# Two-layer graph attention on one core: longer stages for TensorE's row turning, the codes' transfer moved ahead of one adjacency quarter, x loaded ahead of the third quarter

## The chip, the cores and the metric

The kernel runs on one core of one Trainium2 chip. The time is the device time of one execution in microseconds (us). Runs of the kernel before gave 1479.1 us as the median of three, from 1478.78 to 1481.27.

## The reference, cut to what matters

x is 8192 x 128, adj is a symmetric 0/1 matrix of 8192 x 8192 in int32. Two layers of graph attention follow each other, each with a residual and a layer norm:

```
h = x @ W.T + b_W
e = (h @ a1)[:, None] + (h @ a2)[None, :] + b_a ;  e = where(e > 0, e, 0.2 * e)
x = layernorm(x + softmax(where(adj > 0, e, -9e15), axis=1) @ h)
H = x @ W_fc + b_fc
s = (H @ w[:d])[:, None] + (H @ w[d:])[None, :] + b_att
x = layernorm(x + softmax(where(adj > 0, s, -1e9), axis=1) @ H)
```

## The kernel before, in words

**Tiles.** The 8192 rows are 64 tiles of 128. Because exp of a sum is a product, attention over a tile is a matrix product of 0/1 masks with weights that are made once. In the first layer each edge is either above or below the bend of the leaky ReLU, so there are two masks for each tile (pos and neg) and two sets of weights. For each tile TensorE runs 128 matmuls of 258 columns (`multiply`, L1256, its loop at L1263); TensorE's order of the 64 blocks of columns is a fixed list of positions 0 to 63.

**From adjacency to masks (first layer).** For tile t:

- SyncE (SP) asks for the adjacency rows in four quarters of 1 MB (`feed`, L321). A quarter has one buffer, so its next load waits until ScalarE has turned it into flags.
- ScalarE (ACT) turns each quarter into flags (`make_present`, L471) and makes the signs of quarters 2 and 3 (`make_signs`, L481). Signs of a tile wait for the codes of the tile before, since they share a buffer.
- VectorE (DVE) makes the branch of quarters 0 and 1 (L733), joins it with the flags (L742, L750) and packs four quarters into codes (`make_codes`, L754; L759, L764).
- SP asks for a DMA transpose of the codes into `words` (`turn_words`, L329), which waits for the codes, and later stores the words in HBM for the second layer (`store_words`, L338).
- DVE unpacks the words into two masks (`make_masks`, L849; the helper's line is L838).

**From sums to the next layer's features.** ACT scales TensorE's sums into `acc` (L502, L503); DVE folds them, adds the residual, takes mean and variance (`fold_tile`, L885 to L899); GpSimd makes the inverse deviation (L1162, L1164); DVE normalises (`normalise`, L905). TensorE then turns the 128 x 128 result (`transpose_x1`, L1270, the instruction at L1272), ACT copies it (`copy_x1T`, L506, L508), TensorE multiplies it by W_fc (`make_h1`, L1274, L1278), and DVE finishes it (`finish_h1`, L908).

**The order.** Everything is ordered by hand. SP, ACT, DVE and TensorE each have a function `iteration(n)`:

- DVE, iteration n: masks of tile n+1, high edges and codes of n+2, fold of n-1, branch of n+3, `finish_h1` of n-2, normalise n-1, low edges of n+3.
- ACT, iteration n: copies of tile n-1's sums, copy of the turned row block of n-2, flags 0 and 1 of n+3, signs 2, flags 2, signs 3, flags 3 of n+3.
- SP, iteration n > 2: store words n+1, feed quarters 0 and 1 of n+4, turn words n+2, feed quarters 2 and 3.
- TensorE, iteration n: the 128 matmuls of tile n, and between two of them, at positions given by `at`, the turning of tile n-2 and its product with W_fc. TensorE takes its instructions in order, so when the normalised block isn't there at that position, TensorE stands. The table `STAGES` (L1285) says which `at` holds for which tiles, and a later position leaves DVE more time.

**Start.** SP loads x in 16 chunks of 256 KB (`load_x`, L307, L309) with the first tile's four quarters between them (L314). TensorE turns and multiplies the chunks, ACT copies (L459, L463), DVE takes the scores (L701, L705) and the maxima (L710). Among these copies ACT makes the flags of tile 0's quarters.

The second layer (from 1016 us on) reads the stored words and has matmuls of one mask alone (`multiply1`, L1378, L1357).

Of the kernel before, what the change touches and what calls it, by code (L numbers as in the profile page):

```python
# [38 lines left out]
def build_two_layer_gat(nc, x, adj, w0, w0t, b0_col, b0, a12, ba, w1, b1, watt, packer, eye, out):  # L39
# [14 lines left out]
    TILES = N // P  # L54
# [10 lines left out]
    CHUNKS = N // XC  # L65
# [30 lines left out]
    with ctx:  # L96
# [209 lines left out]
        def _(sp):  # L306
            def load_x(first, last):  # L307
                for c in range(first, last):
                    sp.dma_start(x_in[:, c].rearrange("p (k e) d -> p k (e d)", e=2), x_chunks[c]).then_inc(  # L309
                        x_in_landed[c], 16)  # L310

            load_x(0, 6)
            for q in range(QUARTERS):
                sp.dma_start(adj_in[:, q, :], adj_v[0, 0, :, q, :]).then_inc(adj_landed[q], 16)  # L314
                load_x(6 + 4 * q, min(10 + 4 * q, CHUNKS))
            sp.dma_start(ba_sb[:, :], ba.to_broadcast([P, 1])).then_inc(bias_in, 16)
            for dst, src in ((w1_sb[:, :], w1), (b1_row[:, :], b1.to_broadcast([P, D])),
                             (wdst_row[:, :], watt[:, D:2 * D].to_broadcast([P, D]))):
# [2 lines left out]
            def feed(q, n, u=0):  # L321
                sp.wait_ge(present_made, 4 * (2 * u + n - 1) + q + 1)
                sp.dma_start(adj_in[:, q, :], adj_v[n % 2, ds(u + n // 2, 1), :, q, :].rearrange(
                    "o p c -> p (o c)")).then_inc(adj_landed[q], 16)
# [4 lines left out]
            def turn_words(n, u=0):  # L329
                t, b = 2 * u + n, n % 2  # L330
                sp.wait_ge(codes_made, t + 1)
                if n >= 2:
                    sp.wait_ge(masks_made, t - 1)
                    sp.wait_ge(words_stored[b], 16 * (u + n // 2))
                sp.sem_inc(sp_passed, 1)
                sp.dma_start_transpose(words[:, b], codes[:, b, :].bitcast(U16)).then_inc(words_turned[b], 16)

            def store_words(n, u=0):  # L338
                t, b = 2 * u + n, n % 2
                sp.wait_ge(words_turned[b], 16 * (u + n // 2 + 1))  # L340
                sp.dma_start(row(words_dram, t), words[:, b].rearrange("p k i -> p (k i)")).then_inc(
                    words_stored[b], 16)
# [17 lines left out]
            def iteration(n, u=0, fed=True, turned=True, stored=True):  # L360
                if stored:
                    store_words(n + 1, u)
                if n <= 2:
                    turn_words(n + 2, u)
                if fed:
                    feed(0, n + 4, u)
                    feed(1, n + 4, u)
                if turned and n > 2:
                    turn_words(n + 2, u)
                if fed:  # L370
                    feed(2, n + 4, u)
                    feed(3, n + 4, u)

            for t in range(1, 5):
                iteration(t)
            with sp.Fori(0, (TILES - 10) // 2) as u:
                for k in range(2):
                    iteration(k + 5, u)
            iteration(TILES - 5)
            for t in range(TILES - 4, TILES - 2):  # L380
                iteration(t, fed=False)
# [62 lines left out]
        def _(act):  # L444
# [10 lines left out]
            def copy_xT(c):  # L455
                act.wait_ge(xT_done, c + 1)
                if c >= XBUFS:
                    act.wait_ge(h_done, c - XBUFS + 1)
                nc.scalar.copy(xT_sb[:, c % XBUFS, :], xT_ps[c % len(xT_ps)]).then_inc(xT_copied, 1)  # L459

            def copy_h(c):
                act.wait_ge(s12_made, c + 1)
                nc.scalar.copy(h_all[:, c * XT:(c + 1) * XT, :].rearrange("p (n k) d -> p n k d", n=2),  # L463
                               h_ps(c % 2)[:, :, :, 0:D]).then_inc(h_out_act, 1)
# [6 lines left out]
            def make_present(q, n, u=0):  # L471
                t = 2 * u + n
                act.wait_ge(adj_landed[q], 16 * t + 16)
                if n:
                    act.wait_ge(edges_low if q < 2 else edges_high, t)
                act.sem_inc(act_passed, 1)

                nc.scalar.activation(present[:, q, :].bitcast(FLAG), adj_in[:, q, :], ACT.Sigmoid,  # L478
                                     bias=sig_bias[:, 0:1], scale=64.0, saturate=False).then_inc(present_made, 1)
# [9 lines left out]
            for c in range(CHUNKS + 3):  # L489
                if c < CHUNKS:  # L490
                    copy_xT(c)
                if c >= 3 and c - 3 not in h_on_dve:
                    copy_h(c - 3)
                if c in (6, 10, 14):
                    make_present(c // 4 - 1, 0)
            nc.scalar.activation(veps[:, :], sig_bias[:, 0:1], ACT.Exp)
            def copy_acc(n, u=0):
                t, b = 2 * u + n, n % 2
# [715 lines left out]
        def _(pe):  # L1214
# [65 lines left out]
            def turn_top(nth):  # L1280
# [1 line left out]
                nc.tensor.transpose(top_ps, top[:, 2:3].to_broadcast([P, P]), eye_sb[:, :]).then_inc(max1_out, 1)  # L1282


            STAGES = ((5, 13, (50, 63)), (13, 21, (36, 58)), (21, 29, (20, 42)), (29, 37, (12, 32)),  # L1285
                      (37, TILES - 3, (6, 24)))

            def iteration(n, u=0, at=(6, 24)):
                t, b = 2 * u + n, n % 2
                jobs = []  # L1290
                if n == 2:
                    jobs.append((52, lambda: transpose_x1(0, 0)))
                if n == 3:
                    jobs += [(16, lambda: make_h1(0, older=False)), (36, lambda: transpose_x1(1, 1)),
                             (58, lambda: make_h1(1))]
                if n >= 4:
                    jobs += [(at[0], lambda: transpose_x1(t - 2, b)), (at[1], lambda: make_h1(t - 2))]
                if n == TILES - 3:
                    jobs.append((46, lambda: turn_top(1)))
                if n == TILES - 1:  # L1300
                    jobs += [(46, lambda: transpose_x1(t - 1, 1 - b)), (56, lambda: make_h1(t - 1))]
                multiply(t, b, jobs)
# [37 lines left out]
            iteration(4, at=(44, 62))  # L1340
            for begin, end, at in STAGES:
                with pe.Fori((begin - 5) // 2, (end - 5) // 2) as u:
# [79 lines left out]
```

## Time and profile before

| | us |
|---|---|
| runs shown, median (lowest, highest) | 1479.1 (1478.78, 1481.27) |
| profiled execution, its own time | 1477.28 |
| profiled execution, span from the first to the last instruction | 1475.7 |
| TensorE (PE) busy | 1439.8 |
| VectorE (DVE) busy | 1227.0 |
| ScalarE (ACT) busy | 895.1 |

The span is the time between the first and the last instruction that the trace holds; 1.6 us of the profiled execution lie around it. "Busy" is the time in which an engine had an instruction running. A row of the page or of the trace names an engine, a line of the kernel (L1272), the operation and its tiles; a number in square brackets is the idle time ahead of it on its engine, and behind the arrow stands what ended it.

### The profile page before, as it was taken

How to read it: one execution, taken by the hardware profiler on the slowest of the kernel's cores; microseconds unless marked ns; L12 is line 12 of the kernel's file. 1: busy time of each engine (PE TensorE's matmuls, PEld its weight loads, DVE VectorE, ACT ScalarE, POOL GpSimd, SP SyncE). 2: the span in 40 equal slices, each digit the busy share in tenths (PEclk: the TensorE clock that was granted, in tenths of full speed). 3: DMA queues.
4: the chain of work that ended last, by engine and by line, in shares of the span. 5: the costliest groups of instructions: out<-in, count | busy, mean ns of one | idle time of the engine just before them, and what ended most of it. 6: DMA issues, size and time to landing. Idle time of an engine off the chain costs nothing.

```text
span 1475.7 us, 36595 instructions
## 1 busy us (share of the span) xinstructions
PE 1439.8 (98%) x12888; PEld 1266.3 (86%) x12888; DVE 1227.0 (83%) x2794; ACT 895.1 (61%) x772; POOL 365.8 (25%) x517
## 2 busy tenths in 40 slices
PE   8689999999999999999999999999999999999998
PEld 7668888888888888888888888888888888888887
DVE  5998888888988899899888888988777777777775
ACT  6998898888888898888888888862000000000000
POOL 0003242433334243333433333332111111111111
PEclk9889999999999999999999999999999999999999
DMA  8479999999999999999999999961211211112110
GB/s 327 138 247 362 346 342 345 337 341 325 360 335 348 348 344 354 331 352 358 335 345 346 334 329 352 326 162 48 65 55 55 60 55 53 55 58 56 53 53 25
DMA packets 160260, 349.07 MB, mean 237 GB/s; under 512 B 78464, under 2 KB 108032, under 8 KB 127456
## 3 DMA queue, kind: packets, MB, share of 16 engines
q1 hardware_dynamic: 154592, 335.78, 70.5%
q0 software_dynamic: 5056, 12.46, 2.2%
q10 hardware_dynamic: 576, 0.33, 0.1%
q8 instruction: 25, 0.41, 0.1%
q14 instruction: 11, 0.09, 0.0%
HBM read 302.38 MB, written 29.36 MB: 225 GB/s over the span
## 4 chain that ended last, share of the span: by engine, by line
PE 67%; DVE 14%; DMA 9%; issue 3%; POOL 2%; ACT 2%; DVEq 0%; SPq 0%; POOLq 0%; ACTq 0%
PE psum L1263 35%; PE psum L1357 30%; DMA words<-codes 9%; DVE masks L838 5%; DVE edges L759 2%; DVE edges L750 2%; POOL veps L1162 2%; PE psum L1318 1%; DVE codes L764 1%; ACT present L478 1%; POOL rstd L1164 1%; PE psum L1278 1%; DVE edges L742 0%; DVE scratch L885 0%; ACT edges L486 0%
## 5 line engine op out<-in xcount | busy, mean ns | idle before, releaser
L1263 PE MATMUL psum<-wts_neg,masks 128*128 128x258 f16 x3968 | 880.6, 273 | 1.1 <-DVE masks L838 1.1
L1263 PE MATMUL psum<-wts_pos,masks 128*128 128x258 f16 x3968 | 880.7, 272 | 0.0
L478 ACT ACTIVATE present<-adj_in,sig_bias 128x2048 fp8e3<-128x2048 int32 x256 | 504.2, 1993 | 0.5 <-DMA adj_in<-in_adj 0.5
L1263 PEld LDWEIGHTS psum<-wts_neg,masks 128*128 128x128 fp8e4 x3968 | 385.9, 97 | 52.2 <-issue 1.6
L1263 PEld LDWEIGHTS psum<-wts_pos,masks 128*128 128x128 fp8e4 x3968 | 386.7, 97 | 49.5
L1357 PE MATMUL psum<-s_row,masks 128*128 128x258 f16 x3584 | 411.1, 273 | 0.3 <-DVE masks L838 0.3
L1162 POOL TENSOR_TENSOR veps<-mv,eps 128x1 f32<-128x1 f32 x128 | 152.2, 1189 | 991.5 <-DVE mv L899 991.5
L1357 PEld LDWEIGHTS psum<-s_row,masks 128*128 128x128 fp8e4 x3584 | 349.1, 97 | 51.9 <-issue 0.5
L838 DVE TENSOR_SCALAR masks<-words 128x1024 uint16<-128x1024 uint16 x768 | 282.3, 436 | 64.3 <-DMA words<-codes 46.6
L486 ACT ACTIVATE edges<-s_row,neg_thr 128x2048 int8<-128x2048 f32 x128 | 255.2, 1994 | 97.2 <-DVE codes L764 96.9
L676 ACT ACTIVATE acc<-psum,scale_first 128x258 f32<-128x258 f32 x64 | 30.4, 477 | 414.6 <-PE psum L1357 373.4
L733 DVE TENSOR_SCALAR edges<-s_row,thr 128x4096 uint8<-128x4096 f32 x64 | 150.5, 2351 | 0.0
L905 DVE TENSOR_SCALAR scratch<-scratch,mv,rstd 128x128 f32<-128x128 f32 x128 | 44.7, 349 | 73.3 <-POOL rstd L1164 70.7
L759 DVE SCALAR_TENSOR_TENSOR edges<-edges 128x1024 uint32<-128x1024 uint32 x64 | 79.2, 1238 | 6.6
L1047 DVE SCALAR_TENSOR_TENSOR words<-present 128x1024 uint16<-128x1024 uint16 x64 | 78.4, 1225 | 3.9 <-issue 0.3
L750 DVE SCALAR_TENSOR_TENSOR edges<-edges,present 128x1024 uint32<-128x1024 uint32 x64 | 77.8, 1215 | 0.8 <-ACT edges L486 0.8
L742 DVE TENSOR_TENSOR edges<-present,edges 128x1024 uint32<-128x1024 uint32 x64 | 78.0, 1219 | 0.1
L1164 POOL TENSOR_TENSOR rstd<-veps,minus_half 128x1 f32<-128x1 f32 x128 | 72.8, 569 | 10.0
L1357 PE MATMUL psum<-wts_neg,masks 128*128 128x258 f16 x512 | 67.3, 273 | 0.0
L1357 PEld LDWEIGHTS psum<-wts_neg,masks 128*128 128x128 fp8e4 x512 | 49.9, 98 | 7.3
L895 DVE SCALAR_TENSOR_TENSOR scratch<-guarded,rden,x_res 128x128 f32<-128x128 f32 x128 | 45.0, 352 | 7.3
L890 DVE SCALAR_TENSOR_TENSOR guarded<-mean_row,iszero,scratch 128x129 f32<-128x129 f32 x128 | 45.4, 354 | 4.6
(150 smaller groups left out, 954.5 us busy)
## 6 DMA issues: line engine op xcount, KB each, us to landing
adj_in<-in_adj SPq DMA_DIRECT2D x256, 1024.0 KB, 7.3
words_dram<-words SPq DMA_DIRECT2D x64, 256.0 KB, 6.6
present<-words_dram SPq DMA_DIRECT2D x64, 256.0 KB, 2.6
xh_dram<-scratch POOLq DMA_DIRECT2D x64, 128.0 KB, 5.0
wts_pos<-in_x SPq DMA_DIRECT2D x16, 256.0 KB, 9.5
x_res<-xh_dram SPq DMA_DIRECT2D x64, 64.0 KB, 1.8
out<-scratch SPq DMA_DIRECT2D x64, 64.0 KB, 1.6
x_res<-in_x POOLq DMA_DIRECT2D x62, 64.0 KB, 5.4
```

The source lines that it names most:

```text
L478: nc.scalar.activation(present[:, q, :].bitcast(FLAG), adj_in[:, q, :], ACT.Sigmoid, bias=sig_bias[:, 0:1], scale=64.0, saturate=False).th ...
L486: nc.scalar.activation(edges[:, q, :].bitcast(I8), s2_row[:, q * CH:(q + 1) * CH], ACT.Sign, bias=neg_thr[:, ds(t, 1)]).then_inc(signs_mad ...
L733: nc.vector.tensor_scalar(edges[:, 0:2, :].rearrange("p q c -> p (q c)"), s2_row[:, 0:2 * CH], thr[:, ds(t, 1)], NEG_BYTE, ALU.is_gt, ALU. ...
L742: nc.vector.tensor_tensor(to, present[:, 0:2, :].rearrange("p q c -> p (q c)").bitcast(U32), to, ALU.bitwise_and).then_inc(edges_low, 1)
L750: nc.vector.scalar_tensor_tensor(to, to, POS_BITS, present[:, 2:4, :].rearrange("p q c -> p (q c)").bitcast(U32), ALU.bitwise_xor, ALU.bit ...
L759: nc.vector.scalar_tensor_tensor(of[:, 0], of[:, 1], 2, of[:, 0], ALU.logical_shift_left, ALU.bitwise_or).then_inc(pairs_made, 1)
L838: return nc.vector.tensor_scalar(dst[:, QK * q:QK * (q + 1)].rearrange("p k i -> p (k i)").bitcast(U16), src.rearrange("p k i -> p (k i)") ...
L1047: nc.vector.scalar_tensor_tensor(flat, words_in[:, b, :], 1, words_in[:, b, :], ALU.logical_shift_right, ALU.bitwise_or).then_inc(any_made, 1)
L1162: nc.gpsimd.tensor_tensor(veps[:, :], mv[:, b, 1:2], eps[:, :], ALU.add).then_inc(veps_s, 1)
L1164: nc.gpsimd.tensor_tensor(rstd[:, b:b + 1], veps[:, :], minus_half[:, :], ALU.pow).then_inc(done, 1)
L1263: last = nc.tensor.matmul(acc_ps[b][kind][:, 0:COLS], stationary(masks[:, b, kind], j), wts[:, j, :], start=(n == 0), stop=(n == TILES - 1))
L1357: done = nc.tensor.matmul(to[:, 0:COLS], stationary(mask, j), wts[:, j, :], start=(j == GJ * first), stop=(j == GJ * last + GJ - 1))
```

## The change

Three edits.

1. `STAGES`: the stage with positions (50, 63) now holds for tiles 5 to 20 instead of 5 to 12, (36, 58) for 21 to 36 instead of 13 to 20, (20, 42) for 37 to 48 instead of 21 to 28, and the last, (6, 24), for 49 to 60 instead of 37 to 60. The stage (12, 32) is gone. The first number is the position of the turning, the second that of the product with W_fc.
2. SP's iteration asks for the codes' transpose ahead of quarter 1 instead of behind it, for all n > 2.
3. The start loads the last two chunks of x ahead of quarter 2 of tile 0, and ACT makes that quarter's flags at c = 17, behind the copy of the last turned chunk, instead of at c = 14.

```diff
             for q in range(QUARTERS):
                 sp.dma_start(adj_in[:, q, :], adj_v[0, 0, :, q, :]).then_inc(adj_landed[q], 16)
-                load_x(6 + 4 * q, min(10 + 4 * q, CHUNKS))
+                load_x(6 + 4 * q, 10 + 4 * q if q == 0 else CHUNKS if q == 1 else 0)
...
                 if fed:
                     feed(0, n + 4, u)
-                    feed(1, n + 4, u)
                 if turned and n > 2:
                     turn_words(n + 2, u)
                 if fed:
+                    feed(1, n + 4, u)
                     feed(2, n + 4, u)
                     feed(3, n + 4, u)
...
-                if c in (6, 10, 14):
-                    make_present(c // 4 - 1, 0)
+                if c in (6, 10, 17):
+                    make_present((6, 10, 17).index(c), 0)
...
-            STAGES = ((5, 13, (50, 63)), (13, 21, (36, 58)), (21, 29, (20, 42)), (29, 37, (12, 32)),
-                      (37, TILES - 3, (6, 24)))
+            STAGES = ((5, 21, (50, 63)), (21, 37, (36, 58)), (37, 49, (20, 42)), (49, TILES - 3, (6, 24)))
```

## Rows read from the trace of the kernel before

**Rows 1.** The page, its head and part 1: busy us, share, instructions.

```profile
span 1475.7 us, 36595 instructions
PE 1439.8 (98%) x12888; PEld 1266.3 (86%) x12888; DVE 1227.0 (83%) x2794; ACT 895.1 (61%) x772; POOL 365.8 (25%) x517
```

**Rows 2.** Windows: stretch, its us, each engine's busy us, clock, DMA share, GB/s.

```profile
300.00:400.00 100.00, 97.33 (x883) 85.78 (x881) 87.27 (x179) 85.76 (x63) 35.04 (x42) 1.00 1.06 340
600.00:800.00 200.00, 200.00 (x1818) 177.11 (x1817) 178.18 (x367) 175.29 (x127) 70.32 (x84) 1.00 1.04 345
1050.00:1475.00 425.00, 419.50 (x3754) 365.39 (x3751) 313.37 (x891) 28.14 (x59) 45.26 (x122) 1.00 0.19 53
```

**Rows 3.** Waits of PE, whole span: us in total, times, longest us.

```profile
PE psum L1272 <- DVE scratch L905: 4.4, 5, 2.4
PE psum L1263 <- DVE masks L838: 1.1, 3, 0.4
```

**Rows 4.** Timeline of PE, L1272 (start us, us, instruction), in tiles 5, 21, 35, 36, 37, 62.

```profile
163.22 0.27 PE L1272 MATMUL psum<-eye_sb,scratch 128*128 128x128 f32 x1
...
392.55 0.33 PE L1272 MATMUL psum<-eye_sb,scratch 128*128 128x128 f32 x1 [2.36 <-DVE scratch L905]
...
593.43 0.27 PE L1272 MATMUL psum<-eye_sb,scratch 128*128 128x128 f32 x1
607.86 0.27 PE L1272 MATMUL psum<-eye_sb,scratch 128*128 128x128 f32 x1
620.96 0.27 PE L1272 MATMUL psum<-eye_sb,scratch 128*128 128x128 f32 x1
...
981.81 0.27 PE L1272 MATMUL psum<-eye_sb,scratch 128*128 128x128 f32 x1
```

**Rows 5.** Waits of DVE and of ACT, 100 to 950 us.

```profile
DVE masks L838 <- DMA words<-codes: 46.6, 33, 3.0
ACT edges L486 <- DVE codes L764: 95.5, 60, 3.7
```

**Rows 6.** Timeline of DVE: two codes that follow each other with no wait between.

```profile
399.77 0.69 DVE L764 SCALAR_TENSOR_TENSOR codes<-edges 128x512 uint32<-128x512 uint32 x1
...
413.52 0.69 DVE L764 SCALAR_TENSOR_TENSOR codes<-edges 128x512 uint32<-128x512 uint32 x1
```

**Rows 7.** Timeline of SP's queue: quarters 0 and 1, then the turn of tile 13.

```profile
252.93 2.22 SPq L323 DMA_DIRECT2D adj_in<-in_adj  x2
255.49 4.87 SPq L336 DMA_TRANSPOSE words<-codes  x1
```

**Rows 8.** By line: landing of quarter 1 (issued at 254.8), of the turn (255.5).

```profile
DMA to landing us min/median/max: 9.5/9.5/9.5
...
DMA to landing us min/median/max: 9.8/9.8/9.8
```

**Rows 9.** Timelines of DVE and of ACT: who uses these two transfers.

```profile
265.41 2.78 DVE L838 TENSOR_SCALAR masks<-words 128x1024 uint16<-128x1024 uint16 x8 [2.75 <-DMA words<-codes]
...
265.18 3.90 ACT L478 ACTIVATE present<-adj_in,sig_bias 128x2048 fp8e3<-128x2048 int32 x2
```

**Rows 10.** Windows of 2 us around one transpose.

```profile
416.00:418.00 2.00, 2.00 (x21) 1.76 (x19) 1.81 (x4) 2.00 (x2) 0.95 (x1) 1.00 1.02 390
...
420.00:422.00 2.00, 2.00 (x20) 1.78 (x19) 1.48 (x2) 2.00 (x2) 1.79 (x4) 1.00 0.10 28
```

**Rows 11.** Timeline of DVE, the normalise of tiles 3, 19 and 35.

```profile
160.62 0.35 DVE L905 TENSOR_SCALAR scratch<-scratch,mv,rstd 128x128 f32<-128x128 f32 x1 [0.19 <-POOL rstd L1164]
...
392.15 0.34 DVE L905 TENSOR_SCALAR scratch<-scratch,mv,rstd 128x128 f32<-128x128 f32 x1
...
619.74 0.35 DVE L905 TENSOR_SCALAR scratch<-scratch,mv,rstd 128x128 f32<-128x128 f32 x1
```

**Rows 12.** Timeline of ACT at the start: quarter 2's flags, the last copy.

```profile
27.62 2.02 ACT L478 ACTIVATE present<-adj_in,sig_bias 128x2048 fp8e3<-128x2048 int32 x1
...
31.78 0.59 ACT L463 COPY wts_neg<-psum 128x512 f32<-128x512 f32 x1 [1.66 <-DVE s L701]
```

## The prediction

> **What bounds the kernel now.** I read the page's busy times first, then the windows by stage, then TensorE's waits, then the timelines of the places where it waits. TensorE is busy for 1439.8 of 1475.7 us [rows 1], and from 600 to 800 us it is busy for all 200 [rows 2]: there nothing but its own work counts. The second layer is as full, 419.5 of 425 us [rows 2], with a few us of closing work on DVE behind it. So the change, which adds and takes away no TensorE work, can win only what TensorE loses between 108 us, where the plain tiles begin, and 1016 us. From 300 to 400 us it is busy for 97.33 of 100 [rows 2]: something is lost there. The list of waits names it: 4.4 us at the row turning (L1272) for DVE's normalise, five times, up to 2.4, and 1.1 us at the first matmul of a tile for its masks, three times [rows 3].
>
> The loss is larger than these waits, and the starts of L1272 measure it. A tile without any wait takes 14.43 us (593.43 to 607.86 in [rows 4], as in most neighbouring tiles; 64 positions). From tile 36 to 37 the turning moves from position 12 to 6 and the distance is 13.10 [rows 4], so a position is worth 1.33/6 = 0.222 us. From 163.22 (tile 5, position 50) to 981.81 (tile 62, position 6) are 818.6 us [rows 4]. Without loss it would be 57 x 14.43 - 44 x 0.222 = 822.5 - 9.8 = 812.7 us. **5.9 us are lost**, the largest piece of it, 2.36 idle, at tile 21, the first of the stage (20, 42) [rows 4]; the rest in smaller pieces up to tile 38, most of them at the first turning of a stage too.
>
> **Why it is lost.** Each stage wants DVE's normalise earlier within TensorE's tile. From (50) to (6) that is 44 x 0.222 = 9.8 us, which DVE must have gained over TensorE by tile 37. At tile 5 it had 163.22 - 160.97 = 2.3 us in hand [rows 4, 11]. So it must win 7.5 us in 32 tiles, 0.23 a tile. What it really does: from tile 3 to 19 its normalise comes every (392.15 - 160.62)/16 = 14.47 us, slower than TensorE; from 19 to 35 every (619.74 - 392.15)/16 = 14.22 us [rows 11]. Where it doesn't win the time, TensorE stands until it has it.
>
> And why is DVE slow: its loop without any wait takes 413.52 - 399.77 = 13.75 us [rows 6], 0.68 less than TensorE's tile. But it waits for the turned words 33 times, 46.6 us between 100 and 950 [rows 5], 0.8 us a tile, which uses all of it. The words are late since their transpose is queued behind two quarters: quarter 1 issued at 254.8 lands at 264.3, the turn issued at 255.5 lands at 265.3 [rows 8], and DVE starts on it at 265.41 after 2.75 us idle [rows 9].
>
> **Part 1, the turn one quarter earlier.** In a full queue a quarter of 1.05 MB at the 390 GB/s of a window without a transpose [rows 10] takes 2.7 us. With one quarter less ahead, the words of [rows 8] land at 262.6 and DVE's wait of 2.75 falls to about 0. The waits in general are at most 3.0 us [rows 5], so nearly all of them fit into 2.7. Gain for DVE: between 0 (if the landing isn't a matter of the queue) and the whole 0.8 us a tile. I take most of it, as the row of the longest kind is just covered. It is no gain for the span by itself; it lets DVE run ahead at up to 0.68 us a tile until TensorE or the DMA holds it.
>
> What it costs: quarter 1 is now queued behind the transpose. If the queue does the same work in another order, it lands when the words did, 265.3. ACT needs it for its second set of flags at 265.18 + 1.9 = 267.1 [rows 9]. Margin 1.8 us, where it was 2.8. Behind that stands ACT's own idle time ahead of the signs, 95.5/60 = 1.6 us a tile [rows 5]. On SP, quarters 2 and 3 and the store of the words stand behind the turn as before. The transpose itself blocks everything: within 420 to 422 us the queues move 28 GB/s [rows 10], and the hole is some 3 us long with its edges. The price for ACT is from 0 to the case of the rival below; I take 0.
>
> The Trainium skill (Advanced Engine Details and Errata, X-Bar Transpose) says that transposing DMAs on trn2 are as fast as regular ones, at 350 to 400 GB/s. By that the 256 KB of codes would take an estimated 0.7 us, and quarter 1 would lose far less by going behind them; the trace does not agree, with 28 GB/s over 2 us.
>
> **Part 2, longer stages.** The wins that TensorE's stages ask for are now: position 36 at tile 21 instead of 13, 20 at tile 37 instead of 21, 6 at tile 49 instead of 37. In DVE's terms: 14 x 0.222 = 3.1 us less 2.3 in hand = 0.8 us by tile 21; 6.7 - 2.3 = 4.4 us by tile 37; 7.5 us by tile 49. In tiles that is 0.05, 0.14 and 0.17 us each, against 0.68 that DVE could win. A late position could also hold ACT, which copies the turned block in order ahead of two sets of flags: in (50) it gets it at 11.3 us into the tile, its flags 0 and 1 are done at 15.1, and by the order of ACT's and DVE's iterations (flags 3 some 7.6 us later, then edges, codes, fold, branch) the normalise then can't be sooner than some 4 us into its TensorE tile. Tile 21 wants it at 8.0, so this ceiling does no harm. One loop less on TensorE: from tile 36 to 37, where a loop ends, the distance shows no loss, so 0.
>
> Sum of parts 1 and 2: between 0 and 5.9 us, with 0.5 left for odd late words and the last step of 14 positions: **5.4 us**.
>
> **Part 3, the start.** ACT's flags of quarter 2 (27.62, 2.0 us) stood ahead of the last turned chunk's copy; now the copy goes first, up to 1.9 us earlier. But the next thing ACT does is the copy at 31.78, after 1.66 us idle, for DVE's scores [rows 12], and DVE at that point was busy without a gap, so nothing moves up. The flags need 2.0 us and fit in front of 31.78, if the quarter has landed by 29.8; it had landed by 27.62, and two chunks of 0.26 MB more in front are 1.3 us. From -1.7 (if DVE's order gave way) to +1 (if quarter 2 came late); I take 0.
>
> **The sum.** 1477.28 - 5.4 = 1471.9 us for the profiled execution; it lies 1.8 us under the median of the runs shown, so **1479.1 - 5.4 = 1473.7 us**. The tail follows TensorE, its waits at 1016 us (0.8) stay.
>
> **The rivals.**
>
> *A: the stages alone work (1477.0).* The turn is late for another reason than the quarter ahead, and DVE keeps its paces. Speaks for it: the wait for words alternates, many tiles have none. Against: [rows 8], where quarter 1 and the turn land 1.0 us apart. Then: masks late as now 0.7; tile 21's turning free of loss at 163.2 + 16 x 14.43 - 3.1 = 391.0 (391.7 with the 0.7), the normalise at 392.5, 0.8 lost; tile 37 at 618.3 + 1.5 = 619.8 against 620.1, 0.3; tile 49, 12 tiles at 0.08 gained (mean pace 14.35) against 3.1 wanted, 2.1. Lost 3.9 instead of 5.9: 2.0 won, 1477.1.
>
> *B: the DMA is the bound behind the words (1476.4).* The queues move 345 GB/s as a mean [rows 2], 5.0 MB in 14.43 us, and in a stretch without a transpose 390 [rows 10]; with 3 us of hole a tile that is nearly full. If it can't give more, moving the turn helps once, by 2.7 us, and no pace is won. Against it: the 14.22 us over 16 tiles in [rows 11] had the same bytes. The skill (DMA: Bandwidth & Descriptors, Where 436 GB/s comes from) puts the limit of HBM transfers at about 358 GB/s; by that, an estimate, a tile could not go below 13.9 us, which would leave DVE 0.5 us a tile; the windows of 390 are above that figure.
>
> *C: quarter 1 comes too late and the kernel is slower (1486).* SP issues in order, and the turn's own issue took 4.87 us at 255.49 [rows 7] in a full queue. If quarter 1 is issued only at 260.4 and takes its 9.5 us, it lands at 269.9, 2.8 us after ACT wants it. ACT's loop is 14.43 - 1.6 = 12.8 us; it becomes the bound once the added wait is over 1.6 us as a mean of tiles. At 2.8 in every other tile the mean is 1.4, just under. At 0.12 us a tile above TensorE's 14.43, 57 tiles give 6.8 us: 1486. For it: the issue did take 4.87. Against: with one quarter less ahead the issue should block less.
>
> **How the numbers follow.** Forecast (1473.7, by itself 1471.8 to 1475.8) 0.60; A 0.15; B 0.13; C 0.12. The range of 8 in 10 leaves out most of C above and the upper bounds below: 1471.8 to 1479.6. What this measurement tells from no change is about 0.2%, 3 us: faster means under 1476.1. Faster: forecast 0.58 and a part of A and B, 0.06, together 0.64. Same: the rest of A and B and a small piece of forecast and C, 0.25. Slower: 0.11.
>
> **What would show it.** In the changed profile: DVE's wait for words under 15 us instead of 46.6; PE's wait at L1272 under 1.5 us instead of 4.4, none over 0.8; the distance from the turning of tile 5 to that of tile 62 at 813 to 814 us; no ACT wait for adjacency over 5 us in all; the codes' turn landing about 6.5 us after its issue; the 43 us before the first long matmuls unchanged within 0.5. Wrong would be: waits for words that stay above 35 us (A or B), ACT waiting at L478 for adj_in in most tiles (C), or the lost time found again at tiles 49 to 63.

## The result and the profile after

The changed kernel took 1471.55 us (median of 6 runs, 1471.31 to 1472.54); the kernel before 1479.86 us (median of 6 runs, 1478.66 to 1482.32; three of the six are the runs shown before the prediction). The ratio is 0.9943, with a 95% interval from 0.9930 to 0.9956: 8.3 us won. The forecast was 5.4 us won, 1473.7 us, and its range ended at 1471.8: the direction was right, the size too small and the time outside the range. The profiled execution of the changed kernel took 1471.31 us, where the prediction's sum for it had 1471.9.

The page of the changed kernel, its head and part 1, answers to [rows 1]; TensorE's busy time is the same within 0.5 us, the span is 6.0 us shorter:

```profile
span 1469.7 us, 36594 instructions
PE 1439.3 (98%) x12888; PEld 1268.1 (86%) x12888; DVE 1228.2 (84%) x2794; ACT 895.0 (61%) x772; POOL 372.6 (25%) x517
```

Windows of the changed kernel, columns as in [rows 2]. From 300 to 400 us TensorE was busy for 97.33 us and is now busy for all 100:

```profile
300.00:400.00 100.00, 100.00 (x911) 88.65 (x909) 85.66 (x178) 87.64 (x64) 32.50 (x41) 1.00 1.00 343
600.00:800.00 200.00, 200.00 (x1819) 177.22 (x1817) 177.49 (x365) 176.16 (x128) 70.45 (x85) 1.00 1.01 345
```

TensorE's timeline at L1272 in the changed kernel, tiles 5, 21, 37, 49 and 62, answers to [rows 4]. No start has idle time in brackets any more, where tile 21 had 2.36 us:

```profile
163.10 0.27 PE L1272 MATMUL psum<-eye_sb,scratch 128*128 128x128 f32 x1
390.84 0.27 PE L1272 MATMUL psum<-eye_sb,scratch 128*128 128x128 f32 x1
...
618.14 0.27 PE L1272 MATMUL psum<-eye_sb,scratch 128*128 128x128 f32 x1
...
788.18 0.27 PE L1272 MATMUL psum<-eye_sb,scratch 128*128 128x128 f32 x1
...
975.83 0.27 PE L1272 MATMUL psum<-eye_sb,scratch 128*128 128x128 f32 x1
```

From the first to the last of these are 975.83 - 163.10 = **812.73 us**. The prediction had worked out 812.7 for a kernel without any loss here, and 818.59 was the distance before. So in the two profiles everything that TensorE lost between tile 5 and tile 62 is gone, 5.86 us, and that is the 6.0 us of the profiled executions but for 0.12 us in the start. (From the new stage table on, the lines of the changed kernel are one lower: L1317 is L1318 of before, L1356 is L1357.)

The waits of DVE and of ACT in the changed kernel, 100 to 950 us (us in total, times, longest), answer to [rows 5]:

```profile
DVE masks L838 <- DMA words<-codes: 26.3, 19, 4.6
DVE masks L838 <- PE psum L1263: 12.3, 13, 1.2
...
ACT rep L508 <- PE psum L1272: 85.9, 52, 2.0
ACT edges L486 <- DVE codes L764: 14.1, 20, 2.8
...
ACT present L478 <- DMA adj_in<-in_adj: 1.7, 4, 0.7
```

DVE waits for words 26.3 us instead of 46.6. ACT hardly waits for DVE's codes any more (14.1 instead of 95.5) and instead for TensorE's turned block, 85.9 us: DVE and ACT now run ahead of TensorE and are held by it. In the trace of before that wait was 12.9 us in this stretch. ACT's wait for adjacency is 1.7 us in all, so quarter 1, now behind the transpose, is nearly always there in time.

The turn's own rows, by line, from 110 to 950 us in the changed kernel (the issue's ns, min/median/max, then us from issue to landing). The kernel before had 5.0/7.7/9.8 us to landing:

```profile
L336 SPq DMA_TRANSPOSE words<-codes x59: 1237/1247/1637, 111.1 to 938.1; - x59
DMA to landing us min/median/max: 3.6/5.9/9.6
```

### The profile page after: what moved, and what is told of

Its sections match the earlier page's. It is cut to its first block, busy times and chain, and to the rows that moved or that the text cites. A ratio compares the mean times of both kernels' runs of the same rounds, so it can differ in the third digit from the quotient of the medians.

```text
span 1469.7 us, 36594 instructions
## 1 busy us (share of the span) xinstructions
PE 1439.3 (98%) x12888; PEld 1268.1 (86%) x12888; DVE 1228.2 (84%) x2794; ACT 895.0 (61%) x772; POOL 372.6 (25%) x517
## 3 DMA queue, kind: packets, MB, share of 16 engines
q1 hardware_dynamic: 154592, 335.78, 67.3%
## 4 chain that ended last, share of the span: by engine, by line
PE 89%; DVE 5%; ACT 2%; issue 1%; POOL 1%; DVEq 0%; ACTq 0%; POOLq 0%
PE psum L1263 58%; PE psum L1356 30%; PE psum L1278 1%; DVE masks L838 1%; ACT present L478 0%; ACT edges L486 0%; PE psum L1272 0%; POOL veps L1162 0%; DVE edges L759 0%; DVE edges L733 0%; DVE edges L750 0%; DVE wts_pos L287 0%; POOL rstd L1164 0%; ACT s_row L468 0%; DVE scratch L271 0%
## 5 line engine op out<-in xcount | busy, mean ns | idle before, releaser
L1356 PE MATMUL psum<-s_row,masks 128*128 128x258 f16 x3584 | 411.1, 273 | 0.3 <-DVE masks L838 0.3
L1356 PEld LDWEIGHTS psum<-s_row,masks 128*128 128x128 fp8e4 x3584 | 349.1, 97 | 51.8 <-issue 0.5
L838 DVE TENSOR_SCALAR masks<-words 128x1024 uint16<-128x1024 uint16 x768 | 283.9, 438 | 56.2 <-DMA words<-codes 26.3
L508 ACT COPY rep<-psum 128x128 f32<-128x128 f32 x64 | 16.9, 264 | 96.0 <-PE psum L1272 96.0
L1356 PE MATMUL psum<-wts_neg,masks 128*128 128x258 f16 x512 | 67.3, 273 | 0.0
L1356 PEld LDWEIGHTS psum<-wts_neg,masks 128*128 128x128 fp8e4 x512 | 50.0, 98 | 7.3
L1181 POOL TENSOR_TENSOR x_res<-x_res,b_row 128x128 f32<-128x128 f32 x64 | 41.5, 649 | 44.6 <-DMA x_res<-in_x 44.6
```

What stands on the lines that cost most here:

```text
L838: return nc.vector.tensor_scalar(dst[:, QK * q:QK * (q + 1)].rearrange("p k i -> p (k i)").bitcast(U16), src.rearrange("p k i -> p (k i)") ...
L1356: done = nc.tensor.matmul(to[:, 0:COLS], stationary(mask, j), wts[:, j, :], start=(j == GJ * first), stop=(j == GJ * last + GJ - 1))
```

## The experiments

Two theories stood against each other on the size. **V**: the loss at the stages' ends varies from execution to execution, and the one profiled before the prediction was better than the median. **W**: the remaining 2 to 3 us lie elsewhere, in the start, the second layer or around the span. And on the mechanism: which of the three edits carries the gain.

All distances below are from the start of L1272 in tile 5 to that in tile 62, and the loss is the distance less 812.7 us.

### The kernel before again

No edit.

> The kernel before, unchanged, to get a second profile of it and its spread. Theory V (the loss at the stage ends varies from execution to execution, and the one profiled was a lucky one): runs spread over 3 us or more, and in the new profile the distance from the turning of tile 5 to that of tile 62 is above 818.6 us by as much as its time is above 1477.3; time less (distance - 812.7) is 1471.4 in both profiles. Theory W (the 2.4 us between profile and median lie elsewhere: start, second layer, launch): that distance stays at 818.6 +- 0.5 whatever the time.

Measured: 1475.3 us in 12 runs, beside 1477.1 of the kernel before in 29 runs (1474.5 to 1482.1), ratio 0.9985 (0.9973 to 0.9997). The same kernel against itself thus comes out 0.15% apart; an interval of a comparison here is not to be read more finely than that. The profile of this execution, 1474.9 us: the start of L1272 in tiles 5 and 62.

```profile
164.74 0.27 PE L1272 MATMUL psum<-eye_sb,scratch 128*128 128x128 f32 x1
...
979.41 0.27 PE L1272 MATMUL psum<-eye_sb,scratch 128*128 128x128 f32 x1
```

Distance 814.67, loss 1.9 us, 4 us less than in the profile of before. V's first part holds (the loss varies). Two things that I expected of it don't. The loss is smaller here and not larger, so nothing yet says that the first profile was a lucky one. And the time less the loss is not the same in both: 1477.28 - 5.86 = 1471.42, but 1474.90 - 1.94 = 1472.96. These 1.5 us lie in the start, as W had it for a part: the turning of tile 5 begins at 164.74 instead of 163.22. From here on the start is a term of its own.

### The stages alone

```diff
-            STAGES = ((5, 13, (50, 63)), (13, 21, (36, 58)), (21, 29, (20, 42)), (29, 37, (12, 32)),
-                      (37, TILES - 3, (6, 24)))
+            STAGES = ((5, 21, (50, 63)), (21, 37, (36, 58)), (37, 49, (20, 42)), (49, TILES - 3, (6, 24)))
```

> Only the stage table is new. My rival A, worked out before: about 2 us won of the profile's 5.9, so ratio 0.9985, and the distance from tile 5 to 62 at 816.6 us, with DVE's wait for words still near 46 us. If the stages alone carry the gain: ratio 0.995 or less, distance under 814.

Measured: 1476.9 us, ratio 0.9997 (0.9986 to 1.0009): nothing that shows. A's 2 us (0.9985) lie just outside this interval, but inside the 0.15% by which the same kernel differs from itself, so the times alone don't exclude them. The distance is 982.35 - 164.56 = 817.8 us, inside what the kernel before shows by itself. The waits of TensorE (whole span) and of DVE (100 to 950) in this kernel:

```profile
PE psum L1272 <- DVE scratch L905: 4.0, 6, 1.3
```

```profile
DVE masks L838 <- DMA words<-codes: 47.4, 38, 3.3
```

TensorE still waits 4.0 us at the turning, as in [rows 3], in six places instead of five. In this trace five of them lie at tiles 21, 24, 38, 49 and 51: the loss moved to the first tiles of the stages as they now lie. This fits DVE's pace: a longer stage gives DVE more tiles in which to win time, but with 47.4 us of waiting for words DVE wins next to nothing per tile, and the last position asks for the same lead as before.

### The turn alone

```diff
                 if fed:
                     feed(0, n + 4, u)
-                    feed(1, n + 4, u)
                 if turned and n > 2:
                     turn_words(n + 2, u)
                 if fed:
+                    feed(1, n + 4, u)
                     feed(2, n + 4, u)
```

> Only the codes' transpose is asked for ahead of quarter 1. If the lead that DVE wins by it is enough for the short stages (it needs 0.23 us a tile, and the changed kernel's tiles 5 to 9 show it winning 0.6 a tile): distance 5 to 62 at 813 to 814 us, ratio 0.9945, as good as the whole change, and the stages don't matter. If the late positions of the stages are needed as well: distance 815 to 817, ratio 0.997.

Measured: 1472.3 us, ratio 0.9959 (0.9943 to 0.9974). The distance, and DVE's and ACT's waits from 100 to 950 us:

```profile
164.86 0.27 PE L1272 MATMUL psum<-eye_sb,scratch 128*128 128x128 f32 x1
...
977.59 0.27 PE L1272 MATMUL psum<-eye_sb,scratch 128*128 128x128 f32 x1
```

```profile
DVE masks L838 <- PE psum L1263: 34.9, 33, 1.2
...
DVE masks L838 <- DMA words<-codes: 8.4, 8, 2.7
...
ACT rep L508 <- PE psum L1272: 66.7, 54, 2.0
```

812.73 us: the loss is nil with the short stages too. Moving one line of SP's order does the whole of it. DVE waits for words 8.4 us, less than in the full change (26.3), and most of its waiting is now for TensorE. The longer stages even take away margin: behind tile 5 DVE's normalise is ready at least 2.24 us ahead of its turning with the turn alone (tile 22), and at least 1.29 us in the whole change (tile 49, the first of (6, 24)).

### The start alone

```diff
-                load_x(6 + 4 * q, min(10 + 4 * q, CHUNKS))
+                load_x(6 + 4 * q, 10 + 4 * q if q == 0 else CHUNKS if q == 1 else 0)
...
-                if c in (6, 10, 14):
-                    make_present(c // 4 - 1, 0)
+                if c in (6, 10, 17):
+                    make_present((6, 10, 17).index(c), 0)
```

> Only x's last chunks ahead of quarter 2 and its flags at c = 17. My step: nothing, ratio 1.000 within 0.0007, first long matmuls of the tiles (L1318) at 67.3 us as before. Theory W by the start: 1.5 to 2.5 us won, ratio 0.9985, and the spread of the runs gets smaller.

Measured: 1476.6 us, ratio 0.9991 (0.9979 to 1.0003), first shares (L1318) at 67.66 us; the seven profiles of the kernel before, below, have them at 67.3 to 68.3. No effect that can be told from none. W by the start (0.9985, and runs that spread less) is inside this interval as well; the runs still spread over 5.0 us, and the kernel without the start's part, in the section that follows, decides it.

### The whole change again, and without its start

> The changed kernel, unchanged, beside its parts on one chip. If the turn's place is the whole cause: time within 0.7 us of the turn-only kernel (1472.3 on another chip, where the kernel before had 1477.1), distance from the turning of tile 5 to tile 62 at 812.7 us again, spread of the runs under 2 us beyond what the start gives. If stages or start add to it: 1 us or more under the turn-only kernel.

Measured: 1472.1 us, ratio 0.9970 (0.9960 to 0.9981), distance 812.73.

The second kernel leaves out the diff of the start alone.

> The change without its part at the start. My step (start is nothing): same as the whole change within 0.7 us, first shares (L1318) at 67 to 69 us. Theory W by the start: 1 us or more slower than the whole change.

Measured: 1471.7 us, ratio 0.9968 (0.9958 to 0.9979), distance 812.73. The whole change, the change without its start and the turn alone have the same distance to 0.01 us; stages and start add nothing that shows. W by the start wanted the kernel without that part 1 us or more slower; it is 0.4 us faster, and that theory falls.

### Late positions for all tiles

```diff
-            STAGES = ((5, 21, (50, 63)), (21, 37, (36, 58)), (37, 49, (20, 42)), (49, TILES - 3, (6, 24)))
+            STAGES = ((5, TILES - 3, (50, 63)),)
```

> The changed kernel with positions (50, 63) for all tiles 5 to 60, so that the stages never come earlier. My ceiling (late turning holds ACT, and DVE's normalise settles some 4 us into its TensorE tile): no loss up to tile 60, then 2.4 us lost at the turning of tile 61, which is wanted at 1.3 us into the tile; about 2.4 us slower than the changed kernel. If the late position holds nothing: DVE runs on to its limit by TensorE's masks, no loss at 61, equal time. If it holds more than I worked out: waits at L1272 or L1263 inside the stage.

Measured: 1476.2 us, 4.1 above the changed kernel of the same session. TensorE's timeline in tiles 61 and 62, and the wait of ACT that is largest in total (100 to 950 us):

```profile
964.54 0.33 PE L1272 MATMUL psum<-eye_sb,scratch 128*128 128x128 f32 x1 [3.27 <-DVE scratch L905]
980.40 0.27 PE L1272 MATMUL psum<-eye_sb,scratch 128*128 128x128 f32 x1
```

```profile
ACT rep L508 <- PE psum L1272: 110.9, 55, 2.0
```

As the ceiling says: nothing lost inside the stage, and then a wait at tile 61, the first early position. Its size was 3.3 us and 4.7 in all instead of 2.4. The ceiling of 4 us into the tile is what DVE reaches at best (in the changed kernel's stage (50, 63) the trace has the normalise ready up to 7.4 us before it is wanted at 11.2, so at 3.8). At tile 61 it came at 3.3 + 1.3 = 4.6 us, and most of the rest was lost at the two positions that follow, with 0.46 us idle at L1278 and 0.33 at L1282.

DVE waits for words 47.6 us from 100 to 950 us in this kernel, as much as in the kernel before, and up to tile 60 TensorE loses nothing. So the sum of these waits is no measure of the loss by itself: here they only take up time that DVE is ahead. A late position thus costs nothing while it lasts and leaves a debt; stages are needed somewhere, their length isn't critical once DVE is fast.

### The turn ahead of quarter 0 too

```diff
-                if n <= 2:
-                    turn_words(n + 2, u)
-                if fed:
-                    feed(0, n + 4, u)
-                if turned and n > 2:
+                if turned:
                     turn_words(n + 2, u)
                 if fed:
+                    feed(0, n + 4, u)
                     feed(1, n + 4, u)
```

> The changed kernel with the turn asked for ahead of quarter 0 too. Theory Q (the turn's landing is the bytes queued ahead of it): the landing falls again, from a median of 5.9 us to about 4, and DVE's wait for words to under 5 us. TensorE has nothing left to win, so the same time within 1 us, unless quarter 0 now lands too late: it is asked for after the codes, some 2 us later than now, and ACT wants it first; then ACT's wait for adj_in grows from 1.7 us to 20 us or more and the codes come late, up to 1490 us. If the landing is not a matter of the queue: landing stays at 5.9.

Measured: 1472.2 us, ratio 0.9970 (0.9959 to 0.9981), distance 812.73. By line, 110 to 950 us, and the waits of DVE in that kernel (its lines are three lower):

```profile
L336 SPq DMA_TRANSPOSE words<-codes x59: 1232/1242/2484, 111.5 to 938.6; - x59
DMA to landing us min/median/max: 3.0/4.7/6.6
```

```profile
DVE masks L835 <- PE psum L1260: 20.0, 20, 1.2
DVE edges L747 <- ACT present L475: 12.4, 22, 0.7
```

The turn's median landing goes 7.7, 5.9, 4.7 us with two, one and no quarter of the same tile asked for ahead of it. The landings say why. When the turn is issued, 2.5 quarters on average are still in flight in the kernel before, 1.8 in the changed one and 1.3 here; and in all three the turn lands 1.0 to 1.1 us (median) behind the last transfer that SP had issued ahead of it. So its landing follows the queue. The Trainium skill (DMA: Bandwidth & Descriptors, Queues, rings and completion order) says that each DMA engine takes the descriptors of a queue in ring order; these three medians agree with that.

The landing is only a part of why no wait for words is left in DVE's list. SP takes its instructions in order, and quarter 0's load waits for ACT's flags. In the changed kernel the turn stands behind that load and was issued more than 1 us after its codes were done in 24 of 59 tiles between 110 and 950 us, up to 2.35 us; with the turn alone in 9, with late positions throughout in 47, in the kernel before and in this one in none. One such case in the changed kernel: ACT stands 2.03 us for the turned block and only then begins the flags, the codes are done at 594.57, and quarter 0 and the turn follow when the first flags are done:

```profile
593.12 0.27 ACT L508 COPY rep<-psum 128x128 f32<-128x128 f32 x1 [2.03 <-PE psum L1272]
593.33 3.90 ACT L478 ACTIVATE present<-adj_in,sig_bias 128x2048 fp8e3<-128x2048 int32 x2
...
593.88 0.69 DVE L764 SCALAR_TENSOR_TENSOR codes<-edges 128x512 uint32<-128x512 uint32 x1
...
595.50 0.33 SPq L323 DMA_DIRECT2D adj_in<-in_adj  x1
596.10 1.25 SPq L336 DMA_TRANSPOSE words<-codes  x1
```

This edit takes away the quarter ahead and the late issue together, and no run parts them. ACT's wait for adjacency stayed at 1.9 us; what shows instead is DVE waiting 12.4 us for flags, in pieces of 0.6. TensorE had nothing left to win, so the time is the same.

### TensorE kept busy in its early waits

```diff
+            def keep_busy(times):
+                for _ in range(times):
+                    nc.tensor.matmul(h1_ps[:, 0:D], ones[:, :], ones[:, :], start=True, stop=True)
+
+            pe.wait_ge(s2_copied, CHUNKS)
+            keep_busy(30)
             pe.wait_ge(masks_made, 1)
             for n in range(NG):
+                if n == 3:
+                    keep_busy(12)
...
                     if m == 0:
+                        keep_busy(6)
                         pe.wait_ge(masks_made, 2)
```

> The changed kernel with 30, 12 and 6 matmuls of 128 columns without use (their result is thrown away) where TensorE waits at 57.7, 74 and 82 us, to keep its granted clock up (0.70 of full between 58 and 75 us in the changed kernel). If TensorE's slow matmuls at 84 to 87.5 us (16 of them at twice the distance) are on the path: the turning of tile 5 starts 1 to 1.7 us sooner than 163.1 to 164.5, and a version faster than both. If VectorE bounds this stretch, as its waits at 87.5, 101.0 and 107.9 us say: clock up, same start of the tiles within 0.4 us, same time.

And the changed kernel beside it on the same chip:

> The changed kernel beside the one with useless matmuls, on the same chip: distance tile 5 to 62 at 812.7 us a fourth time, time 1471 to 1473; its gain over the kernel before differs from chip to chip only by what the kernel before loses there (8.3 us in the first measurement, 4.5 us on the last chip).

Measured: 1471.67 with the useless matmuls (ratio 0.9952, 0.9936 to 0.9969), 1471.51 without (0.9949, 0.9932 to 0.9966). Windows of the kernel without them, then of the one with them:

```profile
58.00:67.00 9.00, 0.00 (x0) 0.00 (x0) 9.00 (x15) 8.97 (x12) 0.00 (x0) 0.65 0.77 255
84.00:88.00 4.00, 4.00 (x22) 2.91 (x23) 4.00 (x4) 4.00 (x3) 0.00 (x0) 0.57 0.24 98
```

```profile
58.00:67.00 9.00, 7.99 (x70) 7.64 (x68) 9.00 (x16) 8.97 (x12) 0.00 (x0) 1.00 0.79 250
84.00:88.00 4.00, 3.79 (x36) 3.14 (x34) 4.00 (x4) 4.00 (x3) 0.06 (x1) 1.00 0.25 104
```

With the useless matmuls the granted clock from 58 to 67 us was 1.00, where all sixteen other profiles have 0.63 to 0.83; that much they do. Between 84 and 88 us it went from 0.57 to 1.00 and 36 matmuls ran where 22 had, but this isn't shown to be their work, as two of the three profiles of the changed kernel have 1.00 there without them. The first of them:

```profile
84.00:88.00 4.00, 3.67 (x34) 3.03 (x33) 4.00 (x4) 4.00 (x3) 2.36 (x2) 1.00 0.24 90
```

The turning of tile 5 starts at 163.10 us in that profile, at 163.09 in the one with a clock of 0.57, and at 163.16 with the useless matmuls. So the clock of this stretch, high or low, doesn't move the tiles. DVE is busy for all 4.00 us in each of them: it bounds this stretch, and a faster TensorE only waits longer. The kernel with useless matmuls beats the kernel before but not the changed one.

### More profiles of the kernel before

> One more profile of the kernel before, on another chip. Five profiled executions with the order of before's queue or of the change gave: time = (start of the turning in tile 5) + (distance from there to the turning of tile 62) + 495.4 us, within 0.2. Theory V: this holds again, and the distance, which was 818.6 and 814.7 in the two profiles of the kernel before, comes out anywhere from 814 to 822, and the time with it. Theory W: the sum misses by 1 us or more, so that the spread sits in the second layer or around the span.

> The same again, for a fourth distance of the kernel before. V: the sum holds; the distance differs from the others by more than 0.5 us although it is the same kernel and the same chip as the run ahead of it. W: same distance as the run ahead of it.

> A fifth profile of the kernel before, on a further chip, in search of an execution of 1478 us or more, as the first measurement's median was. V: time = start of tile 5's turning + distance to tile 62's + 495.45, within 0.1; for an execution of 1480 the distance is then 819.5 to 821.5, 7 to 9 us above 812.7. W: in such an execution the distance stays under 819 and the rest grows.

> The same again: V the sum holds, W it misses by 1 us or more.

> The same again: V the sum holds, W it misses by 1 us or more.

Each is one profiled execution. With the kernels that bear on it (start and distance from the rows of L1272; "rest" is the time less both; the last columns are DVE's wait for words from 100 to 950 us and TensorE's at L1272 in the whole span, in us; 0.8 of the latter lie behind tile 62). Not in the table are four further kernels with the turn ahead, as start, distance, rest: without the start's part 164.46, 812.73, 495.50; useless matmuls 163.16, 812.73, 495.44; late positions 162.92, 817.48, 495.53; turn first 163.59, 812.73, 495.85.

| execution | us | start, tile 5 | distance | loss | rest | words | L1272 |
|---|---|---|---|---|---|---|---|
| before, as predicted from | 1477.28 | 163.22 | 818.59 | 5.9 | 495.47 | 46.6 | 4.4 |
| before, again | 1474.90 | 164.74 | 814.67 | 1.9 | 495.49 | 42.4 | 1.7 |
| before, third | 1476.56 | 164.01 | 817.11 | 4.4 | 495.44 | 46.3 | 4.0 |
| before, fourth | 1475.99 | 163.90 | 816.64 | 3.9 | 495.45 | 43.6 | 3.0 |
| before, fifth | 1480.58 | 165.18 | 819.94 | 7.2 | 495.46 | 50.4 | 5.2 |
| before, sixth | 1482.22 | 164.34 | 822.42 | 9.7 | 495.46 | 51.7 | 6.8 |
| before, seventh | 1475.73 | 164.10 | 816.15 | 3.4 | 495.48 | 44.0 | 3.1 |
| stages alone | 1477.81 | 164.56 | 817.79 | 5.1 | 495.46 | 47.4 | 4.0 |
| start alone | 1475.82 | 164.25 | 816.09 | 3.4 | 495.48 | 45.7 | 3.4 |
| turn alone | 1473.08 | 164.86 | 812.73 | 0.0 | 495.49 | 8.4 | 0.8 |
| changed | 1471.31 | 163.10 | 812.73 | 0.0 | 495.48 | 26.3 | 0.8 |
| changed, again | 1471.72 | 163.49 | 812.73 | 0.0 | 495.50 | 24.6 | 0.8 |
| changed, third | 1471.29 | 163.09 | 812.74 | 0.0 | 495.46 | 24.2 | 0.8 |

**V holds, with the start as a second part of the spread.** The rest is the same to 0.06 us in all thirteen, and to 0.1 us in three of the four others; with the turn first it is 0.4 us longer, and I have no cause for that. The execution of the kernel before that took 1482.2 us lost 9.7 us between tile 5 and tile 62, the one of 1474.9 lost 1.9; in seven profiles of it the mean loss is 5.2 us. The start varies by 2.0 us in these seven. One condition of V was missed by a hair: the fourth distance should have differed from the others by more than 0.5 us and is 0.47 under the third. In these seven profiles DVE's waits for words are longer in the slower executions, from 42.4 to 51.7 us. TensorE's timeline in the execution of 1482.22 us, tiles 5, 21, 29, 30 and 62:

```profile
164.34 0.27 PE L1272 MATMUL psum<-eye_sb,scratch 128*128 128x128 f32 x1
393.80 0.47 PE L1272 MATMUL psum<-eye_sb,scratch 128*128 128x128 f32 x1 [3.53 <-DVE scratch L905]
...
509.96 0.33 PE L1272 MATMUL psum<-eye_sb,scratch 128*128 128x128 f32 x1 [0.78 <-DVE scratch L905]
526.09 0.33 PE L1272 MATMUL psum<-eye_sb,scratch 128*128 128x128 f32 x1 [1.48 <-DVE scratch L905]
...
986.76 0.27 PE L1272 MATMUL psum<-eye_sb,scratch 128*128 128x128 f32 x1
```

The largest piece is at tile 21, the step to (20, 42), as in [rows 4], only larger. That isn't so in every execution: in the fourth and the seventh profile tile 30, the second of the stage (12, 32), costs most, and in the third tiles 21 and 30 cost the same. The orders with the turn ahead show no loss in any profile but the one with late positions throughout. The 19 runs of the changed kernel spread little, from 1470.7 to 1473.4 us, where the kernel before went from 1473 to 1482.

## Why the prediction was right or wrong

**What bounds the kernel, and where the loss is: right.** The loss-free distance of 812.7 us, worked out from the pace of a tile and the price of a position, came out as 812.73 in every loss-free profile.

**Part 1, the turn: mechanism right, two terms mis-sized.** The landing fell by 1.8 us in the median, not 2.7. The edit takes one quarter from ahead of the turn, but at the turn's issue only 0.7 fewer were in flight on average (1.8 instead of 2.5). DVE's wait for words was to fall under 15 us; it is 26.3 in the changed kernel, 8.4 in the one with the turn alone. I had worked out that a late position holds ACT, for the normalise, and not what this does to the turn: in the stages with late positions ACT waits for the turned block (85.9 us), quarter 0's load waits for ACT's flags, and the turn stands behind that load on SP. From the stage (6, 24) on, behind 788 us, no wait for words is left in the changed kernel. The waits before cost nothing, as DVE is at least 1.29 us ahead at every turning from tile 5 on.

**The hole behind the transpose: the deepest kind taken for all.** The prediction takes from [rows 10] that each transpose leaves a hole of some 3 us, in its price for ACT and in rival B. In the same trace the emptiest window of 2 us between a turn's issue and its landing moves under 60 GB/s for 13 of the 59 turns between 110 and 950 us, and 126 GB/s in the median. Here are the median one, of the turn issued at 600.4 us, and the fullest one, of the turn issued at 857.4:

```profile
604.18:606.18 2.00, 2.00 (x20) 1.76 (x19) 1.68 (x5) 2.00 (x3) 1.81 (x3) 1.00 1.14 126
...
862.60:864.60 2.00, 2.00 (x20) 1.77 (x19) 1.78 (x4) 2.00 (x2) 1.83 (x4) 1.00 1.10 252
```

The prediction's own figures say the same: 345 GB/s over a tile of 14.43 us are 12.8 us at 390 GB/s, which leaves 1.7 us for the hole. So rival B had less ground than it was given.

**Quarter 1 behind the transpose: right.** ACT waits 1.7 us for adjacency; rival C is out. The turn's issue, 4.87 us in [rows 7], which was C's main support, blocks 1.64 us at most in the changed kernel, and 1.92 at most in its two other profiles.

**Part 2, the stages: nothing that shows.** I had summed parts 1 and 2 without dividing them, and rival A gave the stages alone 2.0 us. They bring 0.2 us, ratio 0.9997 (0.9986 to 1.0009), and with the turn ahead there is no loss left for them to save. What A probably had wrong is that it reckoned with mean paces of DVE (14.35 us a tile) from one execution, against single late words. In the trace of the stages alone the largest losses are of that kind: 1.11 us idle at tile 38 and 1.32 at tile 51, each in the second or third tile of a stage, when a late word takes the little lead there is. This was read from one trace and not tested.

**Part 3, the start: right in time.** ACT's copy that stood at 31.78 in [rows 12] stands at 31.74, though the flags of quarter 2 now begin at 28.60. One of its signs was wrong: the first long matmuls (L1307 of before) begin at 44.6 instead of 43.3 us, outside the 0.5 I gave. The sign was too narrow to say anything of the change: in the seven profiles of the kernel before they begin between 43.3 and 45.2, in the third of the changed kernel at 43.1. The shares behind them begin at 67.26 instead of 67.30, as they wait for DVE's masks.

**The sum: the step that failed.** The forecast lies 2.15 us above the measured median. A part is the 0.5 us of the 5.9 that I left over for odd late words, where nothing was left. The larger part is the step from the profile to the median: I put the 1.8 us between them down as an offset that stays in the changed kernel too. The changed kernel's median is 0.24 us above its profiled execution. The table says what the offset mostly was, more of the same loss. The six runs of the kernel before have no profiles, so this is worked out and not seen: their median is 1479.86, and with the table's rest of 495.46 and a start between 163.1 and 165.2 us an execution of that time loses 1479.86 - 495.46 - 812.73 - start = 6.5 to 8.6 us between tiles 5 and 62; the changed kernel loses none. So what is won depends on how much the kernel before loses in a session: 8.3 us in the first, 4.5 and 7.2 us in two others (1476.54 - 1472.07 and 1478.73 - 1471.51). The range's lower end, 1471.8, took the offset for fixed as well and missed the time by 0.25 us. The forecast for the profiled execution, 1471.9 us, which has no such step, was 0.6 us above the 1471.31 measured. Why one session has more late words than another stays open; the landings of the adjacency loads in the slowest profile (median 7.5 us) are hardly longer than in the fastest one of the kernel before (7.1).

## What to carry to other kernels

Where an in-order engine waits at fixed places for a chain that only just keeps pace, look for the transfer inside the chain and for what is queued ahead of it: one line of SP's order was worth the whole change, and rescheduling the waits nothing that shows. A single profile gives one draw of a loss that varies; when runs spread (here from 1473 to 1482 us), work out the loss-free time (here from the distance between two instructions) and forecast to that, not from the profiled loss. Two instructions far apart that every version has in common make a measure to about 0.1 us (the rest above agrees to that in 16 of 17 profiles), where the medians can hardly tell 2 us.

## What the runs showed of the hardware

- Around a DMA transpose of 256 KB the traffic of the queues falls, by very different amounts: in the profile of before the emptiest 2 us between its issue and its landing move from 22 to 252 GB/s, 126 in the median of 59. The case of [rows 10] is one of the deepest: 28 GB/s from 420 to 422 us, with 390 from 416 to 418 and 379 from 422 to 424.
- The transpose lands 1.0 to 1.1 us (median) behind the last transfer ahead of it in the queue, whether 2.5, 1.8 or 1.3 loads of 1 MB were in flight at its issue.
- The issue of a DMA transpose on SP takes at least 1.24 us; with two quarters of its tile ahead of it (the kernel before, seven profiles) it took up to 5.8 us, with one (the changed kernel, three profiles) up to 1.9. What stands behind it on SP waits as long.
- The mean granted clock from 84 to 88 us was 0.57 of full in one profile of the changed kernel (so mostly at 1.2 of 2.4 GHz) and 1.00 in another; the turning of tile 5 came at 163.09 and 163.10 us, since DVE bounded the stretch. From 58 to 67 us, where TensorE otherwise mostly waits, useless matmuls brought the clock from 0.65 to 1.00.
